# Pooling masks added under the scores by TensorE, and one slot of forty not computed, in a transformer block on one core

## The chip, the core and the metric

The program runs on one core of a Trainium2 chip. TensorE (PE) multiplies matrices out of SBUF into PSUM, VectorE (DVE) and ScalarE (ACT) do elementwise work, GpSimd (POOL) issues the gathers and scatters, and SyncE (SP) issues most plain transfers. Each engine runs its own stream of instructions in order, and semaphores tie the streams together. The metric is the device time of one execution in microseconds (us); lower is better.

## What is computed

Two layers are applied to x (8 sequences of 256 tokens, 256 channels): conditioning, a scan attention, a pooling by prompt type, a mixture of experts, an adapter, a quantized attention and two last projections. Two pieces matter here. The first is the pooling. Each sequence has one of three kinds, and the kind decides which positions l a position j may pool over:

```python
attn_in = jnp.tanh(jnp.einsum('bsd,da->bsa', hidden, W1) + b1)
scores = jnp.einsum('bsa,a->bs', attn_in, v)
prefix_m, postfix_m, cloze_m = l <= j, l >= j, l != j
mask = jnp.where(pt == 0, prefix_m[None], jnp.where(pt == 1, postfix_m[None], cloze_m[None]))
masked_scores = jnp.where(mask, scores[:, None, :], NEG_INF)
p = jax.nn.softmax(masked_scores, axis=-1)
cnt = jnp.sum(mask, axis=-1)
pooled = jnp.einsum('bjl,bld->bjd', p, hidden) / cnt[..., None]
```

The second is the mixture of experts on the pooled tokens: each of the 2048 tokens goes to the two best of 8 experts (`h * sigmoid(h) * (x @ w2) @ w3`, inner width 512), and a shared expert takes every token.

## The kernel before

**Tiles.** The 8 sequences make 4 tiles of 2 sequences (512 tokens). The first stages handle two tiles at a time as two streams: stream 0 lives in `arena` and `small_a`, stream 1 in `expert_w` (later `w_in`) and `small_b`. In each function the loop `for u, s in enumerate(streams)` runs the two streams one behind the other on each engine, so work of stream 1 queues behind the same step of stream 0. Each stream has four PSUM banks, `s.bank(0)` to `s.bank(3)`. For each of the two pairs of tiles, the program runs `condition`, `scan_attention`, `pool_prompt` and, on DVE, `route`; these are written out, not looped.

**Pooling (`pool_prompt`).** PE transposes x (line 1896) and multiplies it by W1 into bank 0 (line 1740, the line of the helper `add_up`). ACT copies the transposed rows (852) and takes the tanh (854). PE multiplies the tanh of the 512 tokens by v, broadcast over 128 columns (1903), so that every partition of bank 1 holds the scores of the stream's two sequences. DVE copies the kinds of the pair (1324), works out the counts in 12 small instructions (1328, 1330) and waits for the scores. Then, for each stream, it adds to the scores the three masks times the one-hot kind: three `scalar_tensor_tensor` for each of the two sequences, 512 elements wide (1342), into the SBUF tile `masked`, and it takes the four row maxima (1344). ACT takes four exponentials with their sums (858). DVE scales the weights (1347 to 1350). PE transposes them (1911), ACT copies (862), and PE multiplies them with the tokens; routing follows.

**Slots.** DVE sorts the tokens by expert into blocks of 128, the slots. Rounding each expert up to whole blocks gives `SLOTS = 2 * BLOCKS + NE`, 40 slots, in `SLOT_PAIRS` of 2. POOL scatters the token rows into `slot_in_scratch` (702). For slot k, PE turns the rows (`slot_turn`, 1978), multiplies by the two up weights of the slot's expert (`slot_up`), turns the gated values (`slot_turn_g`, 1993) and multiplies by the down weights (`slot_down`). A loop of 19 rounds with two slots each does, per slot, up of slot k, turn of g of slot k-1, up, turn of slot k+1, and down of slot k-1; behind it the last slot and the rest of the one before are written out. ACT takes a tanh (885), copies g (891), copies the result (895) and issues its store (897). Behind the slots the shared expert takes the fourth tile (`shared_up(3)`, `shared_down(3)`). SP's loads for the next layer and POOL's gathers of the slots' results (713) wait for the last stores.

**Last stages.** A loop over the two pairs runs `adapter`, `attention` and `last_ffn`.

## Time and profile before

| | us |
|---|---|
| median of 3 runs | 1346.42 |
| lowest and highest | 1345.52, 1346.81 |
| the profiled execution | 1344.91 |
| its span in the profile | 1343.0 |
| PE busy, share of the span | 1031.3 (77%) |
| DVE busy | 797.3 (59%) |
| ACT busy | 473.4 (35%) |
| POOL busy | 68.9 (5%) |

The rows further down come from that profiled execution, on the clock of its span. PE is the busiest engine, but stages differ: in the slot stage, from 640 to 852 us, PE is busy all the time, while in the two pooling stages, around 250 and 516 us, PE stands still for some 11 us each. A time of a stage must be read from the chain of waits in that stage, not from the shares. "PEclk" in a table of stretches is the clock that PE was granted: 1.00 is 2.4 GHz, 0.50 is 1.2 GHz. A matmul on f32 operands shows up as two records; one on bf16 operands as one. Ends of matmuls are modelled, so starts are the safer figures.

### The profile page before, as it was taken

How to read it: one execution, taken by the hardware profiler on the slowest of the kernel's cores; microseconds unless marked ns; L12 is line 12 of the kernel's file. 1: busy time of each engine (PE TensorE's matmuls, PEld its weight loads, DVE VectorE, ACT ScalarE, POOL GpSimd, SP SyncE). 2: the span in 40 equal slices, each digit the busy share in tenths (PEclk: the TensorE clock that was granted, in tenths of full speed). 3: DMA queues.
4: the chain of work that ended last, by engine and by line, in shares of the span. 5: the costliest groups of instructions: out<-in, count | busy, mean ns of one | idle time of the engine just before them, and what ended most of it. 6: DMA issues, size and time to landing. Idle time of an engine off the chain costs nothing.

```text
span 1343.0 us, 16428 instructions
## 1 busy us (share of the span) xinstructions
PE 1031.3 (77%) x5274; PEld 614.1 (46%) x5287; DVE 797.3 (59%) x1502; ACT 473.4 (35%) x804; POOL 68.9 (5%) x77
## 2 busy tenths in 40 slices
PE   3996775699967856997999999972599656259945
PEld 1682322366822323643666666541267434136633
DVE  4765996645459975332322332237967573887866
ACT  1314773322147833201222222202257711216751
POOL 0000000000000000071000000152000000000000
PEclk9997887789977877998999999976789976578977
DMA  6000000151320002072111111264000001000000
GB/s 239 1 1 1 0 1 0 63 180 40 142 94 0 1 1 79 16 296 84 43 47 47 43 45 45 88 186 124 3 1 2 1 23 43 0 1 2 2 1 32
DMA packets 37418, 67.68 MB, mean 50 GB/s; under 512 B 7481, under 2 KB 28002, under 8 KB 35810
## 3 DMA queue, kind: packets, MB, share of 16 engines
q1 hardware_dynamic: 27794, 45.27, 10.2%
q0 software_dynamic: 3792, 16.26, 3.2%
q10 hardware_dynamic: 5760, 5.25, 1.2%
q8 instruction: 39, 0.64, 0.2%
q14 instruction: 33, 0.27, 0.1%
HBM read 44.73 MB, written 22.02 MB: 50 GB/s over the span
## 4 chain that ended last, share of the span: by engine, by line
PE 58%; DVE 25%; issue 10%; ACT 5%; SPq 1%; DVEq 0%; DMA 0%; ACTq 0%
PE psum L1740 37%; PE psum L1793 4%; PE psum L2090 3%; PE psum L2102 3%; DVE expert_w L1210 2%; DVE arena L1210 2%; PE psum L1970 2%; PE psum L2120 1%; PE psum L1993 1%; SPq L537 1%; PE psum L2083 1%; ACT expert_w L943 1%; DVE arena L1296 1%; DVE expert_w L1296 1%; PE psum L1978 1%
## 5 line engine op out<-in xcount | busy, mean ns | idle before, releaser
L1740 PE MATMUL psum<-expert_w,arena 128*128 x640 | 221.7, 489 | 4.0 <-DVE arena L1500 2.3
L1740 PEld LDWEIGHTS psum<-expert_w,arena 128*128 128x128 f32 x640 | 116.0, 191 | 53.3 <-issue 45.2
L1491 DVE SCALAR_TENSOR_TENSOR arena<-arena,psum 128x512 f32<-128x512 f32 x40 | 27.5, 687 | 132.3 <-ACT arena L885 132.3
L2046 PE MATMUL psum<-ident_b,arena 128*128 128x128 bf16 x64 | 8.2, 308 | 99.2 <-DVE arena L1014 76.4
L1740 PE MATMUL psum<-arena,w_in 128*128 128x512 f32 (+1 forms) x72 | 51.7, 865 | 12.5 <-DVE arena L1284 12.5
L895 ACT ACTIVATE arena<-psum 128x256 f32<-128x256 f32 x40 | 15.3, 383 | 121.7 <-PE psum L1740 121.7
L2046 PEld LDWEIGHTS psum<-ident_b,arena 128*128 128x128 bf16 x64 | 6.2, 139 | 102.3 <-DVE arena L1014 77.7
L1740 PE MATMUL psum<-arena,expert_w 128*128 128x512 f32 (+1 forms) x112 | 44.5, 560 | 7.0 <-DVE arena L1678 3.9
L885 ACT ACTIVATE arena<-psum 128x512 f32<-128x512 f32 x40 | 23.9, 597 | 70.2 <-PE psum L1740 70.2
L1210 DVE SCALAR_TENSOR_TENSOR arena<-zpad_a,vecs,arena 128x512 f32<-128x512 f32 (+1 forms) x54 | 37.1, 738 | 18.4 <-ACT zpad_a L796 18.4
L1495 DVE SCALAR_TENSOR_TENSOR arena<-arena,psum 128x512 f32<-128x512 f32 x40 | 27.5, 687 | 33.3 <-PE psum L1740 33.3
L1740 PE MATMUL psum<-expert_w 128*128 128x256 f32 (+1 forms) x144 | 39.8, 428 | 4.1 <-DVE expert_w L1520 2.7
L1210 DVE SCALAR_TENSOR_TENSOR expert_w<-zpad_b,vecs,expert_w 128x512 f32<-128x512 f32 (+1 forms) x54 | 36.8, 739 | 9.3 <-ACT zpad_b L796 9.3
L1618 DVE TENSOR_REDUCE small_a<-psum 128x4 f32<-128x1024 f32 (+1 forms) x24 | 29.4, 1224 | 18.8 <-PE psum L2090 17.9
L1618 DVE TENSOR_REDUCE small_b<-psum 128x4 f32<-128x1024 f32 (+1 forms) x24 | 29.4, 1224 | 17.4 <-PE psum L2090 16.5
L1740 PEld LDWEIGHTS psum<-arena,w_in 128*128 128x128 f32 (+1 forms) x72 | 16.4, 246 | 44.8 <-issue 27.1
L1740 PEld LDWEIGHTS psum<-arena,expert_w 128*128 128x128 f32 x112 | 24.3, 221 | 26.0 <-issue 23.6
L1740 PE MATMUL psum<-expert_w,w_in 128*128 128x512 f32 (+1 forms) x72 | 36.1, 633 | 0.0
L1740 PEld LDWEIGHTS psum<-expert_w 128*128 128x128 f32 x144 | 27.0, 190 | 14.5 <-issue 8.4
L1470 DVE SCALAR_TENSOR_TENSOR arena<-arena,psum 128x512 f32<-128x512 f32 x16 | 11.0, 687 | 37.5 <-ACT arena L879 37.5
L943 ACT ACTIVATE arena<-psum,small_a 128x256 f32<-128x256 f32 x64 | 30.3, 474 | 4.7 <-ACT arena L951 2.3
L943 ACT ACTIVATE expert_w<-psum,small_b 128x256 f32<-128x256 f32 x64 | 30.3, 474 | 4.2 <-ACT expert_w L951 2.7
(551 smaller groups left out, 2212.1 us busy)
## 6 DMA issues: line engine op xcount, KB each, us to landing
expert_w<-in_expert_w POOLq DMA_DIRECT2D x5, 1536.0 KB, 13.3
expert_w<-in_expert_w SPq DMA_DIRECT2D x4, 1536.0 KB, 13.5
slot_in_scratch<-expert_w SPq DMA_DIRECT2D x1, 5120.0 KB, 19.1
arena<-slot_in_scratch SPq DMA_DIRECT2D x40, 128.0 KB, 2.0
slot_out_scratch<-arena ACTq DMA_DIRECT2D x40, 128.0 KB, 1.7
expert_w<-x_scratch SPq DMA_DIRECT2D x4, 512.0 KB, 5.4
expert_w<-in_cat_w SPq DMA_DIRECT2D x8, 256.0 KB, 3.7
x_scratch<-arena SPq DMA_DIRECT2D x3, 512.0 KB, 5.4
```

Source lines behind the costliest of these rows:

```text
L885: a(slot_h[q], psum[:, q, :], ACT.Tanh, scale=0.5).then_inc(slot_tanh.sem, 1)
L943: step(t, a(s.probs[bank][:, cols], s.bank(bank)[:, cols], ACT.Exp, bias=s.sm(320 + g.at + bank * g.per + j, 1)), probs_ready if end else ...
L1210: return step(t, v.scalar_tensor_tensor(acc, s.zpad[0:p, which, :, j:j + S], col("conv_k", TAPS * chunk + j, p), acc, ALU.mult, ALU.add), ...
L1296: step(t, v.tensor_tensor_scan(total[:, tokens], one.broadcast_to([P, S]), part[:, tokens], 0.0, ALU.mult, ALU.add), sums_ready if end els ...
L1491: v.scalar_tensor_tensor(slot_h[q], slot_h[q], 1.0, psum[:, q, :], ALU.add, ALU.mult) \
L1495: v.scalar_tensor_tensor(slot_g[q], slot_h[q], 0.5, psum[:, 2 + q, :], ALU.mult, ALU.mult) \
L1618: step(t, v.tensor_reduce(out=s.sm(320 + g.at, 2 * g.per), in_=s.bank(0, 2).rearrange("p a (j k) -> p (a j) k", j=g.per), axis=AX.X, op=AL ...
L1740: ins = mm(dst, lhs, rhs, start=k == 0, stop=k == len(pairs) - 1)
L1793: ins = mm(s.bank(c)[:, k * P:(k + 1) * P], s.scaled[d % 2][:, k, c * P:(c + 1) * P], powers[:, d, :], start=d == 0 and k == 0, stop=d == ...
L1970: ins = mm(psum[:, bank, :], down_weight(m, c), g_buf[:, m, :], start=m == 0, stop=m == FC - 1, skip_group_check=True)
L2090: ins = mm(s.bank(bank)[:, j * g.width:(j + 1) * g.width], s.q_t[lanes, four, g.s * P:(g.s + 1) * P], s.k_t[lanes, four, g.b * S:g.b * S + ...
L2102: ins = nc.tensor.transpose(streams[bank].bank(2)[:, k * P:(k + 1) * P], s.probs[bank][:, k * P:(k + 1) * P], w["ident"][:, :])
```

## The change

In the pooling, DVE multiplies a bf16 identity by each of the three one-hot kinds of each sequence (six diagonal matrices of 128x128 per stream, in the new tile `kinds`), before it works out the counts. PE waits for them and for the tanh, and then multiplies each diagonal by its mask, which adds the masks into banks 0 and 1 (three bf16 matmuls of 512 columns per sequence), and adds the scores on top, one f32 matmul of 512 columns per sequence. DVE takes the maxima from PSUM in one instruction per stream, and ACT reads the exponentials' input from PSUM. The six wide additions per stream and the tile `masked` are gone.

With tokens in whole blocks of 128 at most 39 slots can be filled (8 experts, 4096 picks), so the last slot is not computed: PE, DVE and ACT leave out its up, gate and down steps and its store. Its rows are still loaded and turned, since that sits in the loop.

```diff
-CHAIN = {"dve_1": 256, "act_1": 56, "dve_3": 178, "act_3": 66}
+CHAIN = {"dve_1": 254, "act_1": 56, "dve_3": 178, "act_3": 66}
...
-                self.masked = unit(3, 2).rearrange("p (g l) -> p g l", g=4)
+                self.kinds = unit(3).bitcast(BF16)[:, 0:BT * 3 * P].rearrange("p (b k n) -> p b k n", b=BT, k=3)
...
+        for late in (pe_up_late, h_tanh_late, h_read_late, g_ready_late, pe_down_late):
+            late.before -= 1
...
             for p in (0, 1):
-                pool.wait_ge(slot_stored[p].sem, slot_stored[p].at(SLOT_PAIRS, 0))
+                pool.wait_ge(slot_stored[p].sem, slot_stored[p].at(SLOT_PAIRS - p, 0))
...
                     for g in range(4):
-                        step(t, a(s.pool_w[:, g, :], s.masked[:, g, :], ACT.Exp, bias=s.sm(8 + g, 1),
+                        scores = s.bank(g // 2)[:, (g % 2) * S:(g % 2 + 1) * S]
+                        step(t, a(s.pool_w[:, g, :], scores, ACT.Exp, bias=s.sm(8 + g, 1),
...
-            slot_tanh_of(SLOT_PAIRS - 1, 1)
             slot_out_of(SLOT_PAIRS - 1, 0)
-            slot_out_of(SLOT_PAIRS - 1, 1)
...
                 for u, s in enumerate(streams):
                     for b in range(BT):
+                        for k in range(3):
+                            end = (b, k) == (BT - 1, 2)
+                            step(t, v.tensor_scalar(s.kinds[:, b, k, :], ident_b[:, :], s.sm(600 + 3 * b + k, 1), None, ALU.mult),
+                                 kinds_ready if end else None, wait=end)
...
-                    done = [None, None]
-                    for k in range(3):
-                        for b in range(BT):
-                            dst = s.masked[:, 2 * b:2 * b + 2, :]
...
-                            done[b] = step(t, v.scalar_tensor_tensor(dst, pool_mask[:, k, :, :], s.sm(600 + 3 * b + k, 1), src,
-                                                                     ALU.mult, ALU.add), wait=k == 2 and b == 1)
-                    step(t, v.tensor_reduce(out=s.sm(8, 4), in_=s.masked, axis=AX.X, op=ALU.max, negate=True), score_max)
+                    step(t, v.tensor_reduce(out=s.sm(8, 4), in_=s.bank(0, 2).rearrange("p b (j l) -> p (b j) l", j=2),
+                                            axis=AX.X, op=ALU.max, negate=True), score_max)
...
-            slot_gate(SLOT_PAIRS - 1, 1)
...
                 for u, s in enumerate(streams):
+                    pe.wait_ge(kinds_ready.sem, kinds_ready.at(t, 1, u))
                     pe.wait_ge(score_hid.sem, score_hid.at(t, 1, u))
-                    mm(s.bank(1), w["v_col"][:, 0:1].broadcast_to([HID, P]), s.score_h, start=True, stop=True) \
-                        .then_inc(pe_score.sem, 1)
+                    for b in range(BT):
+                        for k in range(3):
+                            mm(s.bank(b), s.kinds[:, b, k, :], pool_mask[:, k, :, :].rearrange("p j l -> p (j l)"),
+                               start=k == 0, stop=False, skip_group_check=True)
+                    for b in range(BT):
+                        rows = s.score_h[:, b * S:(b + 1) * S][:, None, :].broadcast_to([HID, 2, S])
+                        ins = mm(s.bank(b).rearrange("p (j l) -> p j l", j=2), w["v_col"][:, 0:1].broadcast_to([HID, P]), rows,
+                                 start=False, stop=True, skip_group_check=True)
+                    ins.then_inc(pe_score.sem, 1)
...
-            slot_step(SLOT_PAIRS - 1, 1, last=True)
-            slot_turn_g(SLOT_PAIRS - 1, 1)
-            slot_down(SLOT_PAIRS - 1, 1)
+            slot_turn_g(SLOT_PAIRS - 1, 0)
+            slot_down(SLOT_PAIRS - 1, 0)
```

DVE's order in the pooling of the first pair, before: `small_a` and `small_b` hold each stream's kinds, counts and maxima, and line 1342 is the addition of masks.

```order
178 L1328 TENSOR_SCALAR small_b<-pool_count,small_b 128x2
179 L1330 SCALAR_TENSOR_TENSOR small_b<-pool_count,small_b 128x2 x2
180 L1328 TENSOR_SCALAR small_b<-pool_count,small_b 128x2
181 L1330 SCALAR_TENSOR_TENSOR small_b<-pool_count,small_b 128x2 x2
182 L1342 SCALAR_TENSOR_TENSOR arena<-pool_mask,small_a,psum 128x512 x2
183 L1342 SCALAR_TENSOR_TENSOR arena<-pool_mask,small_a,arena 128x512 x4
184 L1344 TENSOR_REDUCE small_a<-arena 128x4
185 L1342 SCALAR_TENSOR_TENSOR expert_w<-pool_mask,small_b,psum 128x512 x2
186 L1342 SCALAR_TENSOR_TENSOR expert_w<-pool_mask,small_b,expert_w 128x512 x4
187 L1344 TENSOR_REDUCE small_b<-expert_w 128x4
```

The same place in the changed kernel (1332 is a diagonal, 1337 and 1339 are the counts):

```order
172 L1327 COPY small_a<-kind 128x6
173 L1327 COPY small_b<-kind 128x6
174 L1332 TENSOR_SCALAR arena<-ident_b,small_a 128x128 x6
175 L1332 TENSOR_SCALAR expert_w<-ident_b,small_b 128x128 x6
...
183 L1339 SCALAR_TENSOR_TENSOR small_b<-pool_count,small_b 128x2 x2
184 L1344 TENSOR_REDUCE small_a<-psum 128x4
185 L1344 TENSOR_REDUCE small_b<-psum 128x4
```

The twelve diagonals stand ahead of the counts, and behind the counts the two reductions follow each other with nothing between them. On PE, at the scores of the first pair, the difference is this (`v_col` is v; 1903 and 1911 are 1910 and 1919 in the changed kernel):

```order
 L1740 MATMUL psum<-expert_w,w 64x512 x2
-L1903 MATMUL psum<-arena,v_col 128x512
-L1903 MATMUL psum<-expert_w,v_col 128x512
-L1911 MATMUL psum<-ident,arena 128x128 x8
-L1911 MATMUL psum<-ident,expert_w 128x128 x8
+L1906 MATMUL psum<-pool_mask,arena 128x512 x6
+L1910 MATMUL psum<-arena,v_col 128x512 x2
+L1906 MATMUL psum<-pool_mask,expert_w 128x512 x6
+L1910 MATMUL psum<-expert_w,v_col 128x512 x2
+L1919 MATMUL psum<-ident,arena 128x128 x8
+L1919 MATMUL psum<-ident,expert_w 128x128 x8
```

One score matmul per stream has become six mask matmuls and two score matmuls. On ACT, behind the loop of the slots (its branch is the first row), before: 885 is a tanh, 891 the copy of g, 895 the copy of the result, 897 its store, and 879 belongs to the shared expert.

```order
331 L990 COMPARE_AND_BRANCH
332 L885 ACTIVATE arena<-psum 128x512
333 L891 ACTIVATE arena<-psum 128x512
334 L895 ACTIVATE arena<-psum 128x256
335 L897 DMA slot_out_scratch<-arena 128x256
336 L891 ACTIVATE arena<-psum 128x512
337 L895 ACTIVATE arena<-psum 128x256
338 L897 DMA slot_out_scratch<-arena 128x256
339 L879 ACTIVATE arena<-psum 128x512 x4
```

And in the changed kernel (896, 900, 902 and 884 are the same steps as 891, 895, 897 and 879):

```order
331 L995 COMPARE_AND_BRANCH
332 L896 ACTIVATE arena<-psum 128x512
333 L900 ACTIVATE arena<-psum 128x256
334 L902 DMA slot_out_scratch<-arena 128x256
335 L884 ACTIVATE arena<-psum 128x512 x4
```

The tanh, the second copy of g, the second copy of a result and its store are gone.

## Rows read from the trace of the kernel before

**Rows 1.** The page: chain that ended last, share of the span by engine.

```profile
PE 58%; DVE 25%; issue 10%; ACT 5%; SPq 1%; DVEq 0%; DMA 0%; ACTq 0%
```

**Rows 2.** Chain in order of time, first pair's pooling: start us, us, what.

```profile
250.07 4.07 DVE arena L1342 x6
...
255.42 4.07 DVE expert_w L1342 x6
...
259.51 1.23 DVE small_b L1344
...
260.82 0.61 ACT expert_w L858 x2
...
265.04 1.97 PE psum L1911 x8
```

**Rows 3.** Timeline, first pair: start us, us, engine, line, operation, tiles, count, idle before.

```profile
247.66 0.47 DVE L1330 SCALAR_TENSOR_TENSOR small_b<-pool_count,small_b 128x2 f32<-128x2 f32 x2
...
248.84 1.12 PE L1903 MATMUL psum<-arena,v_col 64*128 64x512 f32 x2
...
262.37 1.97 PE L1911 MATMUL psum<-ident,arena 128*128 128x128 f32 x8 [11.34 <-DVE arena L1350]
...
263.14 0.19 ACT L858 ACTIVATION_READ_ACCUMULATOR expert_w<-expert_w,small_b 128x1 f32 x1
...
266.80 4.88 PE L1740 MATMUL psum<-arena 128*128 128x256 f32 x16
```

**Rows 4.** The chain again, second pair's pooling.

```profile
515.28 1.06 PE psum L1903 x2
...
531.40 1.97 PE psum L1911 x8
```

**Rows 5.** Stretches: us, busy PE, PEld, DVE, ACT, POOL, PEclk, DMA share, GB/s.

```profile
244.00:252.00 8.00, 7.03 (x22) 2.37 (x20) 5.57 (x18) 4.69 (x5) 0.00 (x0) 1.00 0.57 197
252.00:263.00 11.00, 0.63 (x3) 0.63 (x4) 10.11 (x18) 4.48 (x15) 0.00 (x0) 0.51 0.00 0
...
640.00:852.00 212.00, 212.00 (x804) 131.33 (x803) 62.86 (x111) 52.91 (x109) 0.00 (x0) 1.00 0.14 44
```

**Rows 6.** Timeline, PE, attention: eight bf16 matmuls of 512 columns, and the next.

```profile
960.46 1.89 PE L1740 MATMUL psum<-arena,tern_qk 128*128 128x512 bf16 x8 [0.80 <-ACT arena L929]
962.18 1.89 PE L1740 MATMUL psum<-expert_w,tern_qk 128*128 128x512 bf16 x7
```

**Rows 7.** Timeline, end of the slot stage.

```profile
852.60 0.38 ACT L895 ACTIVATE arena<-psum 128x256 f32<-128x256 f32 x1 [3.02 <-PE psum L1740]
...
858.20 0.38 ACT L895 ACTIVATE arena<-psum 128x256 f32<-128x256 f32 x1 [2.80 <-PE psum L1740]
...
862.08 13.90 PE L1740 MATMUL psum<-arena,expert_w 128*128 128x512 f32 x32
...
865.34 1.05 POOL L713 DMA_INDIRECT expert_w<-slot_out_scratch,slots  x1 [253.79 <-DMA slot_out_scratch<-arena]
...
875.81 7.03 PE L1970 MATMUL psum<-arena,expert_w 128*128 128x512 f32 x16
```

**Rows 8.** Groups by form: busy us, mean ns of one, idle before.

```profile
L1344 DVE TENSOR_REDUCE small_a<-arena 128x4 f32<-128x1024 f32 x2 | 2.4, 1220 | 0.1
...
L1618 DVE TENSOR_REDUCE small_a<-psum 128x4 f32<-128x1024 f32 x16 | 19.6, 1224 | 12.7 <-PE psum L2090 12.4
...
L858 ACT ACTIVATE expert_w<-expert_w,small_b 128x256 f32<-128x256 f32 x8 | 4.1, 508 | 5.9 <-DVE small_b L1344 5.7
...
L943 ACT ACTIVATE expert_w<-psum,small_b 128x256 f32<-128x256 f32 x64 | 30.3, 474 | 4.2 <-ACT expert_w L951 2.7
...
L1577 DVE TENSOR_SCALAR expert_w<-ident,small_b 128x128 f32<-128x128 f32 x24 | 5.2, 281 | 0.2
```

**Rows 9.** The chain again: a pause of PE behind the first pair's routing.

```profile
287.30 2.81 issue
```

**Rows 10.** Stretches again: behind that pause, and in the middle of the attention.

```profile
290.00:291.00 1.00, 0.89 (x2) 0.30 (x3) 0.77 (x4) 0.00 (x0) 0.00 (x0) 0.50 0.84 278
...
993.00:1068.00 75.00, 68.54 (x806) 47.95 (x806) 50.47 (x64) 57.74 (x112) 0.00 (x0) 1.00 0.01 2
```

More of the change, by code:

```diff
@@ L392, in adaln_attention_ffn @@
         score_hid = signal("score_hid")
+        kinds_ready = signal("kinds_ready")
         pe_score = signal("pe_score")
@@ L627, in _ @@
             for p in (0, 1):
-                sp.wait_ge(slot_stored[p].sem, slot_stored[p].at(SLOT_PAIRS, 0))
+                sp.wait_ge(slot_stored[p].sem, slot_stored[p].at(SLOT_PAIRS - p, 0))
             sp.wait_ge(ids_in.sem, 16)
@@ L1326, in pool_prompt @@
                     for b in range(BT):
+                        for k in range(3):
+                            end = (b, k) == (BT - 1, 2)
+                            step(t, v.tensor_scalar(s.kinds[:, b, k, :], ident_b[:, :], s.sm(600 + 3 * b + k, 1), None, ALU.mult),
+                                 kinds_ready if end else None, wait=end)
+                for u, s in enumerate(streams):
+                    for b in range(BT):
                         cnt = s.sm(56 + 2 * b, 2)
@@ L1901, in pool_prompt @@
                 for u, s in enumerate(streams):
+                    pe.wait_ge(kinds_ready.sem, kinds_ready.at(t, 1, u))
                     pe.wait_ge(score_hid.sem, score_hid.at(t, 1, u))
-                    mm(s.bank(1), w["v_col"][:, 0:1].broadcast_to([HID, P]), s.score_h, start=True, stop=True) \
-                        .then_inc(pe_score.sem, 1)
+                    for b in range(BT):
+                        for k in range(3):
+                            mm(s.bank(b), s.kinds[:, b, k, :], pool_mask[:, k, :, :].rearrange("p j l -> p (j l)"),
+                               start=k == 0, stop=False, skip_group_check=True)
+                    for b in range(BT):
+                        rows = s.score_h[:, b * S:(b + 1) * S][:, None, :].broadcast_to([HID, 2, S])
+                        ins = mm(s.bank(b).rearrange("p (j l) -> p j l", j=2), w["v_col"][:, 0:1].broadcast_to([HID, P]), rows,
+                                 start=False, stop=True, skip_group_check=True)
+                    ins.then_inc(pe_score.sem, 1)
                 for u, s in enumerate(streams):
@@ L1958, in shared_up @@
                         pe.wait_ge(ready.sem, ready.at(t, m - 1))
+                    if (j, m) == (3, 0):
+                        pe.wait_ge(slot_t_ready.sem, slot_t_ready.at(SLOT_PAIRS, 0))
                     if (j, m) == (3, 1):
-                        pe.wait_ge(slot_out_ready.sem, slot_out_ready.at(SLOT_PAIRS, 0))
+                        pe.wait_ge(slot_out_ready.sem, slot_out_ready.at(SLOT_PAIRS - 1, 1))
                     add_up(psum[:, 5 + n % 2, :], [(up_weight(1, c, m), x[:, c, :]) for c in range(DC)]) \
@@ L2004, in slot_down, with slot_step @@
                     .then_inc(pe_slot_out.sem, 1)
-            def slot_step(i, k, last=False):
+            def slot_step(i, k):
                 slot_up(i, k, 0, pe_slot_h)
@@ L2010, in slot_step @@
                 slot_up(i, k, 1, pe_slot_u)
-                if not last:
-                    slot_turn(i, k + 1)
+                slot_turn(i, k + 1)
                 slot_down(i, k - 1)
```

7 lines of the change are left out of this document (2 added, 5 removed).

## Prediction, made before the changed kernel ran

> **What bounds the kernel now.** I read the page's chain of the work that ended last first. It lies on PE for 58% and on DVE for 25% [rows 1], so a removed DVE step pays only where DVE stands in that chain. The chain in order of time, in the window of the first pooling, answers that [rows 2]: from the first score matmul at 248.84 us [rows 3] it goes through the six mask additions of stream 0 and its reduction, then through those of stream 1, then through stream 1's exponentials on ACT and its scaling on DVE, and back to PE at 265.04. All that serial DVE work is in the chain, and the timeline shows its other side: PE stands still for 11.34 us before line 1911 [rows 3]. The second pair has the same chain, 515.28 to 531.40 [rows 4]. The other place is the slot stage, where the table of stretches has PE busy 212.00 of 212.00 us at full clock [rows 5], so PE work taken out shortens it one for one.
>
> **The pooling, before.** From the first score matmul at 248.84 [rows 3] to stream 1's transposes at 265.04 [rows 2] are 16.20 us per pair (16.12 in the second pair, whose chain takes up PE a little after the matmul's start).
>
> **The pooling, after.** I add up the new chain from the same start.
> - Masks: 12 bf16 matmuls of 512 columns. Eight such take 962.18 - 960.46 = 1.72 us at full clock [rows 6], 0.215 each, so 2.58 us. PE was at 1.00 over 244 to 252 [rows 5] and is busy right up to the masks, so full clock is the value I take; half clock would double it. Weights change with each matmul in rows 6 too, so their loads are in the 0.215. If they stuck out by 0.1 each, that would be 1.2 us more per pair.
> - Scores: 4 f32 matmuls of 512 columns, two records each. 32 such records take 875.81 - 862.08 = 13.73 us [rows 7], 0.429 each; 8 of them are 3.43 us. The moving operand here repeats a sequence's scores by a stride of nought; I take the same price.
> - From PE's last column to DVE's start: before, the two records that start at 248.84 fill 0.86 us, and DVE starts at 250.07 [rows 2, 3]: 0.37 us.
> - One reduction of 1024 elements: 1.22 from SBUF and 1.22 from PSUM [rows 8]. Stream 0's reduction runs while PE works for stream 1 and doesn't count. The page "VectorE: DVE Perf Modes" of the Trainium skill (section "The TRN2 errata") speaks against this part: it gives a PSUM source 120 fixed cycles where an SBUF source has 58. At its 0.96 GHz that is an estimated 0.06 us more per reduction, 0.13 us in all on the new chain; the two rows differ by 0.004 us, so the trace does not bear the rule out here.
> - Hand-over to ACT: stream 1's reduction starts at 259.51 and takes 1.23, its first exponential starts at 260.82 [rows 2]: 0.08.
> - Four exponentials with their sums: 260.82 to 263.33 [rows 2, 3], 2.51 us. From PSUM one takes 0.474 instead of 0.508 [rows 8], so 0.14 less: 2.37. The bounds are 2.37 and 2.51.
> - Hand-over, scaling on DVE and hand-over to PE: 263.33 to 265.04 [rows 2, 3], 1.71.
>
> The sum is 2.58 + 3.43 + 0.37 + 1.22 + 0.08 + 2.37 + 1.71 = 11.76 us, so a pair gains 16.20 - 11.76 = 4.44 us, and two gain 8.88.
>
> **What hides the rest.** The 12 diagonals stand ahead of the counts on DVE; the counts queue behind them, and PE waits for them. The nearest row has f32 ones: 24 fill 5.2 us, 0.22 each where they overlap, and one alone takes 0.281 [rows 8]. That is 2.6 us for 12; the bounds are nothing (bf16 might go by unseen) and 3.4 us (no overlap). DVE ended the counts at 247.66 + 0.47 = 248.13 [rows 3]; now at 250.7, at most 251.5. Stream 0's scores come at 248.84 + 3.01 + 0.37 = 252.2, so even the dear end is covered by 0.7 us. Without cover each us would cost a us. Stream 0 itself doesn't end last: its exponentials end at about 256.1, DVE is free of stream 1's reduction at 256.45, so its transposes start at about 258.1, and stream 1's at 248.84 + 11.76 = 260.6. Routing hangs behind PE's transposes of stream 1; the next pair's conditioning behind routing; and, in the second pair, the sort on DVE, POOL's scatters and SP's late loads of experts too. All of them shift together.
>
> **The slot.** Slot 39 loses its two ups, its gate, its turn of g, its down and its store, not the load and turn of its rows, which the loop keeps. ACT's copy of slot 37's result starts at 852.60, and that of slot 38's at 858.20 [rows 7]. Behind the first of these copies the changed kernel does for slot 38 what the old one did for slot 39 behind the second: issue of a store, copy of g, down, and `shared_up(3)`, which started at 862.08. So all that moves forward by 858.20 - 852.60 = 5.60 us. Counted on PE alone it is 8 records of 512 columns and 8 of 256, 3.43 + 1.72 = 5.2 without the turn of g, which is the lower bound. POOL's first gather waited until 865.34 for the last store to land [rows 7], and SP's loads for the adapter queue behind the same wait. Both waits are now for slot 38's store, which moves by the same 5.6, so neither becomes the bound.
>
> **The sum.** 8.88 + 5.60 = 14.48 us. The profiled execution took 1344.91, 1.5 below the median of the runs, so it would come to 1330.4; for the median I predict 1346.42 - 14.5 = **1331.9 us**, a ratio of 0.989.
>
> **The rivals.**
> - *PE keeps its full clock through the shorter pause.* The granted clock was 0.51 over 252 to 263, while PE stood still for 11.34 us [rows 3, 5]. Now it pauses from 254.9 to 258.1, 3.2 us. Against: a pause of 2.81 us at 287.30 [rows 9] was followed by 0.50 at 290 [rows 10]. If the clock stayed full, stream 1's transposes (1.97) would take half of that, and the 16 records of 256 columns behind them 3.44 instead of 4.88 [rows 3]: together 2.4 us a pair, 1329.5 with one and 1327.1 with both. "TensorE: Matmul & The Clock Gate" of the Trainium skill (Part 1) says that the throttled state is the default and that activity releases it. By that rule a shorter pause can only help.
> - *The new PE work is dearer, or half clock lasts longer behind the pause.* Weight loads that stick out give back 2.4 us in two pairs, and a clock that returns 3 us later behind each pause gives back another 1.5 each: 1334.3 to 1337.3. For it: behind the pause come short transposes with gaps between. Against: rows 6 are of nearly the masks' form.
> - *Mask and score matmuls at half clock.* They would cost 6.0 us more a pair, so the pooling would lose 1.6 a pair: 1346.4 - 5.6 + 3.2 = 1344.0, no change that can be measured. Against: 1.00 up to 252 [rows 5]. That the change doesn't do what it says (the last slot's work still runs) would give 1337.5; the order of instructions speaks against it.
> - *Slower than before.* From 993 to 1068 PE works 68.54 of 75 us at 1.00 [rows 10], and much the same in the second pair. All that work arrives 14.5 us earlier, at another phase of whatever sets the clock. Each us at 0.50 there costs about half a us, so if the clock came back late, it would decide from 14.5 us in each of the two stretches; at 25 us in each the time is 1331.9 + 25 = 1357. For it: the clock is at 0.50 in several other stretches. Against: PE leaves hardly a pause there, and three runs lie within 1.3 us though nothing ties them to a phase.
>
> **How the numbers follow.** The forecast, 1330 to 1334, has 0.59; full clock in one pair or both, 1327 to 1330, 0.19; dearer PE work or a slot that stays, 1334 to 1337.5, 0.15; no change to be measured 0.04; slower 0.03. The range from 1327 to 1337 leaves out little more than the last two. A measurement can tell about 0.2%, 2.7 us, from no change: faster by more has 0.93, within it 0.04, slower by more 0.03.
>
> **What would show it.** The masks' matmuls 0.215 apart; 11.8 us from the first of them (new line 1906) to stream 1's transposes (1919); DVE idle ahead of both reductions at 1344, which shows the diagonals hidden; exponentials at 0.47; the clock ahead of and behind line 1919; the first slot's turn 8.9 us earlier and `shared_up(3)` 14.5; and the stages behind it as long as before, to a us or two. The prediction is wrong if DVE still ends last between scores and exponentials for both streams, if those two starts don't move by 8.9 and 14.5, or if the last stages change in length.

## The result, and the profile after

| | before | after |
|---|---|---|
| median, us | 1346.07 (1345.52 to 1346.81, 4 runs) | 1326.67 (1323.75 to 1329.01, 4 runs) |
| ratio, 95% interval | | 0.9854 (0.9831 to 0.9878) |
| profiled execution's own time, span, us | 1344.91, 1343.0 | 1329.01, 1327.1 |

The change makes the kernel 19.4 us faster. The forecast was 14.5 us, and the time lies 0.3 us under the lower end of the range. Two things stand out already: the runs of after lie 5.3 us apart where those of before lay 1.3 apart, and the profiled one is the slowest of them.

**The pooling** did nearly what was forecast. This is the chain in order of time through the first pair's pooling of the changed kernel (start us, us, what), which answers to [rows 2]. Line 1906 are the masks, 1910 the scores, 1344 the reduction, 863 the exponentials, 1351 the scaling, 1919 the transposes.

```profile
251.26 1.40 PE psum L1906 x6
252.66 1.91 PE psum L1910 x4
254.57 1.40 PE psum L1906 x6
255.97 1.93 PE psum L1910 x4
...
257.99 1.24 DVE small_b L1344
...
259.31 0.57 ACT expert_w L863 x2
...
262.18 1.15 DVE expert_w L1351 x4
...
263.38 1.97 PE psum L1919 x8
265.35 18.90 PE psum L1740 x96
284.25 2.81 issue
```

DVE's additions are gone from it, and PE's masks and scores stand in their place. The timeline of the same stretch (start us, us, engine, line, operation, tiles, count, idle before) shows who waits now:

```profile
247.42 1.06 DVE L1332 TENSOR_SCALAR arena<-ident_b,small_a 128x128 bf16<-128x128 bf16 x6
...
248.52 1.06 DVE L1332 TENSOR_SCALAR expert_w<-ident_b,small_b 128x128 bf16<-128x128 bf16 x6
...
251.19 1.47 PE L1906 MATMUL psum<-pool_mask,arena 128*128 128x512 bf16 x6
...
254.68 1.23 DVE L1344 TENSOR_REDUCE small_a<-psum 128x4 f32<-128x1024 f32 x1 [2.00 <-PE psum L1910]
...
257.99 1.23 DVE L1344 TENSOR_REDUCE small_b<-psum 128x4 f32<-128x1024 f32 x1 [2.09 <-PE psum L1910]
```

DVE is idle for 2.00 and 2.09 us ahead of the two reductions, so the diagonals are hidden. From the first mask at 251.19 to stream 1's transposes at 263.38 are 12.19 us, against 16.20 from the first score matmul to the same transposes before [rows 2, 3]. The second pair's chain is much the same:

```profile
522.73 1.97 PE psum L1919 x8
```

It starts at 510.61, so it takes 12.12 us where it took 16.12 [rows 4]. A pair gains 4.0 us (4.4 were forecast).

**The clock behind the pooling** is better than before. Stretches of the changed kernel (us, busy PE, PEld, DVE, ACT, POOL, PEclk, DMA share, GB/s), and under them two of the kernel before:

```profile
252.00:263.00 11.00, 7.32 (x26) 2.97 (x23) 5.70 (x17) 5.34 (x18) 0.00 (x0) 0.93 0.16 49
261.00:268.00 7.00, 5.91 (x23) 4.97 (x23) 5.78 (x17) 2.69 (x5) 0.00 (x0) 0.53 0.01 2
268.00:284.00 16.00, 16.00 (x90) 14.34 (x89) 7.05 (x35) 3.07 (x3) 0.00 (x0) 0.99 0.24 98
288.00:291.00 3.00, 3.00 (x8) 1.14 (x7) 2.91 (x6) 0.00 (x0) 0.00 (x0) 1.00 1.04 347
```

```profile
263.00:280.00 17.00, 16.30 (x85) 14.52 (x84) 11.38 (x39) 4.42 (x6) 0.00 (x0) 0.80 0.16 63
290.00:293.00 3.00, 2.89 (x4) 0.75 (x4) 2.68 (x8) 0.00 (x0) 0.00 (x0) 0.50 0.96 324
```

The 96 matmuls behind the transposes take 18.90 us where they took 20.29, and behind the next pause PE goes on at 1.00 where it went on at 0.50. So PE's work moves forward by another 1.39 us ahead of that pause and by 1.55 us behind it. In the second pair the 96 matmuls take 18.95 us where they took 20.24, 1.29 less. Together that is 4.2 us.

Taken over all profiles of this case, those of the experiments below too, the 1.39 us come back wherever the pooling's pause wasn't filled with other work: from stream 1's transposes to the next pair's conditioning are 23.7 to 23.8 us with the new pooling and 25.1 to 25.2 with the old one. The 1.55 us are not always kept. From that conditioning to the second pooling the kernel before takes 225.1 us in this profile, but six of the eight such profiles with the old pooling take 222.0, and the two of the changed kernel 223.5 and 224.5.

**The slot stage** ends as forecast. The timeline of its end answers to [rows 7] (line 900 is the copy of a slot's result, 2003 the turn of g, 896 its copy):

```profile
843.38 0.60 PE L2003 MATMUL psum<-ident,arena 128*128 128x128 f32 x4
845.81 1.99 PE L1740 MATMUL psum<-expert_w,arena 128*128 x8 [1.83 <-ACT arena L896]
847.64 4.88 PE L1740 MATMUL psum<-arena,expert_w 128*128 128x512 f32 x11
```

```profile
843.58 0.38 ACT L900 ACTIVATE arena<-psum 128x256 f32<-128x256 f32 x1 [3.02 <-PE psum L1740]
...
850.84 1.05 POOL L717 DMA_INDIRECT expert_w<-slot_out_scratch,slots  x1 [249.27 <-DMA slot_out_scratch<-arena]
```

The first copy is 9.02 us earlier (852.60 to 843.58) and `shared_up(3)` 14.44 (862.08 to 847.64), so the slot's removal gives 5.42 us there (5.60 were forecast). POOL's first gather moved with it, from 865.34 to 850.84.

In this one execution that adds up. It lost 2.35 us in the start-up, ahead of anything that the change touches; it gained 4.01 + 4.00 us (pooling), 4.2 (clock behind it), 5.42 (slot) and 0.1 between; it lost 1.0 at the start of the slot stage (half clock at 613 to 619 us) and gained 1.4 in the last stages: 15.9 us of span. But this is the slowest of four runs. What makes the others up to 5.3 us faster isn't in this profile.

### The profile page after: what moved, and what is told of

Its sections match the earlier page's. It is cut to its first block, busy times and chain, and to the rows that moved or that the text cites. A ratio compares the mean times of both kernels' runs of the same rounds, so it can differ in the third digit from the quotient of the medians.

```text
span 1327.1 us, 16437 instructions
## 1 busy us (share of the span) xinstructions
PE 1031.4 (78%) x5298; PEld 610.5 (46%) x5299; DVE 783.9 (59%) x1500; ACT 471.6 (36%) x801; POOL 69.0 (5%) x77
## 4 chain that ended last, share of the span: by engine, by line
PE 58%; DVE 26%; issue 10%; ACT 5%; SPq 1%; DVEq 0%; DMA 0%; ACTq 0%
PE psum L1740 36%; PE psum L1793 4%; PE psum L2099 3%; PE psum L2111 3%; DVE expert_w L1213 2%; DVE arena L1213 2%; PE psum L1980 2%; PE psum L2129 1%; SPq L541 1%; PE psum L2003 1%; DVE arena L1299 1%; PE psum L2092 1%; DVE expert_w L1299 1%; ACT expert_w L948 1%; DVE arena L1292 1%
## 5 line engine op out<-in xcount | busy, mean ns | idle before, releaser
L1740 PE MATMUL psum<-expert_w,arena 128*128 x624 | 217.6, 492 | 4.2 <-DVE arena L1501 2.3
L1619 DVE TENSOR_REDUCE small_a<-psum 128x4 f32<-128x1024 f32 (+1 forms) x24 | 29.4, 1225 | 19.5 <-PE psum L2099 18.8
L1619 DVE TENSOR_REDUCE small_b<-psum 128x4 f32<-128x1024 f32 (+1 forms) x24 | 29.4, 1225 | 18.2 <-PE psum L2099 17.2
L1740 PEld LDWEIGHTS psum<-expert_w 128*128 128x128 f32 x144 | 27.0, 190 | 14.4 <-issue 8.4
```

The costliest lines, as they stand in the source:

```text
L1619: step(t, v.tensor_reduce(out=s.sm(320 + g.at, 2 * g.per), in_=s.bank(0, 2).rearrange("p a (j k) -> p (a j) k", j=g.per), axis=AX.X, op=AL ...
L1740: ins = mm(dst, lhs, rhs, start=k == 0, stop=k == len(pairs) - 1)
```

## Experiments

They ran in four groups, each on one chip with the kernel before beside it. Its median was 1344.58 us in the first group (`e1` to `e4`), 1343.39 in the second (`e5` to `e8`), 1344.39 in the third (`e9` to `e12`) and 1344.09 in the fourth (`e13`, `e14`). A gain given below is against the kernel before of the same group.

### The parts one by one

The first two kernels hold one part of the diff each. Only the pooling (all that the diff has on kinds, masks and scores; forty slots):

```
+ step(t, v.tensor_scalar(s.kinds[:, b, k, :], ident_b[:, :], s.sm(600 + 3 * b + k, 1), None, ALU.mult), ...)
...
+ mm(s.bank(b), s.kinds[:, b, k, :], pool_mask[:, k, :, :].rearrange("p j l -> p (j l)"), ...)
```

> The pooling part of the change alone; all forty slots are computed. My sum gave 8.9 us for it, and the whole change measured 19.4 at the median where 14.5 was forecast. Theory A (the clock: with a pause of PE of 3 us instead of 11 fewer and shorter half-clock stretches follow, in the pooling and behind it): this part alone gives the surplus too, 12 to 14 us faster than before. Theory B (the surplus sits in the last slot's removal or behind it): 8 to 9 us faster. The sum of the parts by either is 19.

Measured: 1334.59 us, ratio 0.9927 (0.9909 to 0.9945), so 10.0 us faster. Neither theory has that (12 to 14, or 8 to 9).

Only the slot (nothing of slot 39 is computed; the pooling is as before; these are its last lines on PE, the others are left out):

```
- slot_step(SLOT_PAIRS - 1, 1, last=True)
- slot_turn_g(SLOT_PAIRS - 1, 1)
- slot_down(SLOT_PAIRS - 1, 1)
+ slot_turn_g(SLOT_PAIRS - 1, 0)
+ slot_down(SLOT_PAIRS - 1, 0)
```

> The fortieth slot's removal alone; the pooling as before. Theory A: 5.4 us faster, the shift read at the end of the slot stage in the trace, and the last stages as long as before to 1 us. Theory B: 10 us faster.

Measured: 1329.24 us (1327.27 to 1330.71), ratio 0.9878 (0.9863 to 0.9893). **The slot's removal alone gives 15.3 us**, where its own work is 5.4; neither theory has that (5.4, or 10). The changed kernel once more:

> The changed kernel once more, for a second profile and more times. Its first four times spread over 5.3 us where before spreads over 1.3. Theory A: the median stays near 1326.7, the spread stays several us, and this profile has half-clock stretches of TensorE in other places than the first, with the time following their sum at about half a us per us. Theory C (start-up: the first profile began its work 2.3 us later than before's, so the loads at the start vary): the difference between the two profiles is there before 60 us of the span already.

Measured: 1323.41 us (1320.95 to 1326.31), ratio 0.984 (0.9823 to 0.9856), 21.2 faster. The parts alone sum to 25.3 us. They don't add. By the trace's record of the granted clock the first profile of the changed kernel has 335.2 us at half clock and this one 322.8, and their spans are 5.5 us apart, as theory A has it. Theory C is wrong for these two: the first mask starts at 251.19 and at 251.22 us.

The kernel before with idle matmuls in the pause of the pooling (48 and 4 of 128x512 bf16), so that PE doesn't stand still:

```
+ for _ in range(48 if u == 0 else 4):
+     mm(s.bank(2), ident_b[:, :], pool_mask[:, 0, :, :].rearrange("p j l -> p (j l)"), start=True, stop=True, ...)
```

> The kernel before, with 48 more bf16 matmuls of 512 columns in PE's pause of 11.3 us in each pooling and 4 in the short pause behind stream 0's transposes; their results are overwritten unread, nothing else changes. They keep TensorE at work while DVE adds the masks. Theory A: the clock stays at 1.00 through lines 1911 and 1740, which gives 2.4 us a pair, and with other half-clock stretches behind it 4 to 7 us in all. Theory B or C: within 1 us of before, since PE was waiting there.

Measured: 1341.03 us (1339.01 to 1342.33), ratio 0.9978 (0.9968 to 0.9988). The clock behind that pause is worth 3.6 us in the total. That is more than B and C allow and a little under A's 4 to 7. It is real, but it doesn't explain the slot.

### Where the slot's surplus lies

The profile of the slot-only kernel has a shift of 6.0 us at the first adapter transposes (888.24 us before, 882.26 here). Then come the same instructions. Before:

```profile
888.24 1.97 PE L2021 MATMUL psum<-ident,expert_w 128*128 128x128 f32 x8 [5.40 <-DVE expert_w L1516]
...
895.48 3.78 PE L2031 MATMUL psum<-expert_w,ones 1*128 1x512 f32 x4
899.19 3.78 PE L2035 MATMUL psum<-ident,arena 128*128 128x128 f32 x16
```

Slot only:

```profile
882.26 1.97 PE L2022 MATMUL psum<-ident,expert_w 128*128 128x128 f32 x8 [5.37 <-DVE expert_w L1517]
...
889.50 2.23 PE L2032 MATMUL psum<-expert_w,ones 1*128 1x512 f32 x4
891.65 2.05 PE L2036 MATMUL psum<-ident,arena 128*128 128x128 f32 x16
```

The stretches tell why. Before, and then slot only:

```profile
887.00:897.00 10.00, 7.19 (x18) 4.92 (x19) 5.22 (x12) 0.95 (x2) 4.77 (x5) 0.51 0.65 222
897.00:904.00 7.00, 7.00 (x22) 4.92 (x21) 0.00 (x0) 0.00 (x0) 3.36 (x4) 0.50 0.30 88
```

```profile
880.00:890.00 10.00, 6.18 (x17) 4.59 (x18) 6.21 (x15) 0.40 (x1) 4.21 (x5) 0.50 0.73 242
890.00:900.00 10.00, 8.63 (x45) 6.26 (x44) 3.02 (x10) 0.84 (x3) 6.36 (x8) 1.00 0.26 80
```

In both, PE waits 5.4 us for DVE before line 2021, and the clock falls to half in that wait. By the trace's record of the granted clock it falls, in the kernel before, 1.1 us ahead of the transposes and stays low for 17.1 us; in the slot-only kernel it falls 2.5 us ahead and stays low for 10.2. The wait and the work are the same. Only where the fall lies against them differs. That is worth 3.7 us by the end of stream 0's adapter. The attention gives 2.2 more, and the end of the pair takes them back. The second pair then runs its adapter fast as well, before and slot only:

```profile
1124.94 3.78 PE L2031 MATMUL psum<-expert_w,ones 1*128 1x512 f32 x4
1128.65 3.78 PE L2035 MATMUL psum<-ident,arena 128*128 128x128 f32 x16
```

```profile
1115.26 1.99 PE L2032 MATMUL psum<-expert_w,ones 1*128 1x512 f32 x4
1117.18 2.05 PE L2036 MATMUL psum<-ident,arena 128*128 128x128 f32 x16
```

By the starts of the two pairs' first transposes, the first pair takes 229.5 us before and 225.8 here, the second 225.3 and 220.9. From line 2021 to the end the slot-only kernel takes 446.6 us and the kernel before 454.7.

The two profiles of the changed kernel differ in the same way, with the same code. The first, and the one of the repeated run:

```profile
881.02 3.78 PE L2040 MATMUL psum<-expert_w,ones 1*128 1x512 f32 x4
884.72 3.78 PE L2044 MATMUL psum<-ident,arena 128*128 128x128 f32 x16
```

```profile
882.14 2.27 PE L2040 MATMUL psum<-expert_w,ones 1*128 1x512 f32 x4
884.34 2.05 PE L2044 MATMUL psum<-ident,arena 128*128 128x128 f32 x16
```

From line 2030 to the end they take 453.3 and 446.7 us (a text below has 455.5 for the first, which these rows don't give). That gave the theory that the next runs test: the last stages can run in two or more ways of unlike length, and the point at which they begin, against the fall of the clock, picks one (the texts below call it P, position). The rival S says that something of the slot's own brings the surplus.

### Moving the last stages on purpose

Idle matmuls on PE between the last slot product and `shared_up(3)` move everything behind them and leave the wait as it is. Three in the kernel before, five in the slot-only one, one in the changed one:

```
+ for _ in range(3):
+     mm(psum[:, 7, :], w["ident"][:, :], pooled_of[3][:, 0, :], start=True, stop=True, ...)
  shared_up(3, range(FC))
```

> The kernel before (forty slots, pooling as it was), with three idle 128x512 float32 matmuls of the shared product's shape (0.43 us each in rows 7, 1.3 us together) on TensorE between the last slot product and the shared product of the last group. Nothing of the computation is left out. Theory P (position): what the last stages cost hangs on where they begin against the moments at which the granted clock may change, and 1.3 us moves the kernel before to the place that the thirty-nine-slot kernel had; it then pays 1.3 us and gains about 8 behind the first adapter transposes: about 1337.9 us against 1344.6, and the first two adapter steps of 4 and 16 matmuls take 2.2 and 1.9 us in its profile instead of 3.7 and 3.6. Theory S (structure): the surplus of the slot's removal comes from something that the fortieth slot did itself (its rows, its stores, its gathers); then work added in its place only costs, about 1345.9 us, and the two steps keep 3.7 and 3.6 us.

> Only thirty-nine slots, the pooling as before, and five such idle matmuls (2.15 us) ahead of the last group's shared product. Theory P: the position of the last stages goes back to that of the kernel before, so the 2.15 us cost about 10: 1339.4 us against the 1329.2 without them, with 3.7 and 3.6 us for the two adapter steps. Theory S: they cost what they take, 1331.4 us, and the two steps keep 2.2 and 1.9 us.

> The changed kernel with one idle matmul (0.43 us) in the same place. In the two profiles of the changed kernel the last stages took 455.5 us and 446.8 us, with the first adapter transposes 1.1 us later against the clock's changes in the second. Theory P: 0.43 us moves the slower kind of execution towards the quicker one, so that the runs lie together near the quicker end, about 1322, or stay mixed at 1320 to 1330; a median below the 1323.4 of the changed kernel is possible though work was added. Theory S: 1323.8 us, as spread as without it.

Measured: 1343.17 us (1340.48 to 1345.93), 1337.52 (1336.52 to 1338.28) and 1323.09 (1320.28 to 1327.04). Such a matmul took two records of 0.43 us, not one, so the moves were twice as long as meant and ended elsewhere. This row of the five is from the slot-only kernel:

```profile
858.30 4.46 PE L2221 MATMUL psum<-expert_w,ident 128*128 128x512 f32 x10
```

By the profiles the five moved the transposes by 4.2 us; the gain fell from 15.3 to 5.9 us, so they cost 9.4. The three moved them by 2.2 and cost nothing. S wants 4.3 and 2.6 and is wrong in both, but P's numbers were for other places. In both profiles the clock falls just as the transposes begin, a third way, with 447.9 and 452.4 us from there to the end. The single matmul in the changed kernel cost what it takes (20.3 us of gain, against 21.2), and its runs stayed as spread, which both theories allow.

Then the same with finer steps, `psum[:, 7, 0:P]` and `w["ident"]` as both operands: six of them in the kernel before, nine in the slot-only one.

> The kernel before with six idle 128x128 float32 matmuls (about 0.23 us each by the adapter's transposes and products, 1.4 us together) between the last slot product and the last shared product. The idle matmuls of 128x512 in the first two delay runs took 0.86 us each, twice what was reckoned, so that those runs put the last stages at other places than meant; this one aims at the right place. The first adapter transposes begin 1.1 us after the fall of the clock in the kernel before and 2.6 us after it in the kernel with thirty-nine slots. Theory P (position): with 1.4 us more they begin 2.5 us after it, the half clock there lasts as in the thirty-nine-slot kernel, and the two adapter steps of 4 and 16 matmuls take 2.2 and 1.9 us instead of 3.7 and 3.6: about 1337 us where the kernel before has 1343 to 1345, though work was added. Theory S (structure): 1345 to 1346 us, steps unchanged.

> Thirty-nine slots, pooling as before, nine such idle matmuls (about 2.1 us) in the same place. Theory P: the first adapter transposes go from 2.6 us after the fall of the clock to 1.2 us after a later one, as in the kernel before; the two steps take 3.7 and 3.6 us, the time is 1329.2 + 2.1 + 8.2 = 1339.5 us. Theory S: 1331.3 us and the two steps keep 2.2 and 1.9 us. The run with 4.3 us of idle matmuls had 1337.5.

Measured: **1336.84 us** (1335.14 to 1338.42), ratio 0.9954 (0.9939 to 0.9969), for the first. The kernel before gets 7.5 us faster by useless work that moves its transposes by 1.2 us (the forecast on record was 1337). Its profile:

```profile
889.63 1.97 PE L2021 MATMUL psum<-ident,expert_w 128*128 128x128 f32 x8 [5.31 <-DVE expert_w L1516]
...
896.86 2.35 PE L2031 MATMUL psum<-expert_w,ones 1*128 1x512 f32 x4
899.14 2.05 PE L2035 MATMUL psum<-ident,arena 128*128 128x128 f32 x16
```

And 1338.78 us (1335.98 to 1341.52), ratio 0.9968 (0.9956 to 0.998), for the second: idle work that moves the transposes by 1.9 us takes the slot-only kernel's gain from 15.3 to 5.6 us (forecast 1339.5 us), and its steps are slow again:

```profile
887.50 3.78 PE L2032 MATMUL psum<-expert_w,ones 1*128 1x512 f32 x4
891.21 3.78 PE L2036 MATMUL psum<-ident,arena 128*128 128x128 f32 x16
```

Both signs came out, each within 1 us of P's number. S, which had 1345 to 1346 and 1331.3 us, is refuted. What stays open is why the kernel before nearly always runs the long way though nothing in the code ties it to the clock; that was not tried. The profiles show this much: PE does not come to a stage at just any moment of the clock. In the sixteen profiles the first score or mask of the first pooling starts anywhere from 247.7 to 253.5 us, yet always 16.7 to 17.3 us behind the end of the last spell of half clock.

Over the profiles whose wait wasn't filled, sorted by how far ahead of the first transposes the clock fell:

| fall ahead of the transposes, us | from the transposes to the end, us | profiles |
|---|---|---|
| 0.9 to 1.3 | 453.3 to 455.0 | before, before warmed, after, after warmed (below), slot only + 9 |
| 2.2 to 2.5 | 445.4 to 446.7 | after again, slot only, after + 1, before + 6 |
| 3.3, or just as they begin | 447.9 to 452.5 | pooling only, slot only + 5, before + 3 |

("+ 9" and the like: with so many idle matmuls.) The first fall alone doesn't settle the time: the two profiles in which it comes just as the transposes begin differ by 4.5 us. The second pair has two ways of its own. In the four profiles of the middle row its adapter meets a spell of 23.9 us at half clock, and the pair takes 219.1 to 220.9 us; in all others, those with filled waits too, the spell is 34.1 us and the pair takes 224.2 to 225.5.

### Filling the waits

If the fall is due to the wait, then work in the wait should take it away. 22 idle matmuls of 128x128 behind `shared_down(3)` (5.1 us, in the 5.4 us wait), in the changed kernel and in the kernel before:

```
  shared_down(3)
+ for _ in range(22):
+     mm(psum[:, 5, 0:P], w["ident"][:, :], w["ident"][:, :], start=True, stop=True, ...)
```

> The changed kernel with 22 idle 128x128 float32 matmuls (about 5.1 us) behind the last shared product, in the 5.4 us in which TensorE waits for VectorE before the first adapter transposes (rows like those at 882.8 to 888.2 us of the kernel before). The wait stays; only TensorE works in it. Theory P, with the pause as what brings the half clock: the clock stays full through the first adapter steps, the slow kind of execution (1326 to 1329) vanishes for the first pair, and the median falls to 1316 to 1320. If the half clock comes from something else: unchanged, 1323 to 1324, or some tenths more if the idle work overruns the wait.

> The kernel before with the same 22 idle matmuls in its 5.4 us wait. Theory P: the half clock of the first adapter steps goes, 1343.4 falls to 1335 to 1339, and the distance to the changed kernel with the same filling is the sum of the direct parts (14.5 by the prediction's sum, with the pooling's clock up to 18). Theory S: 1343 to 1344 us.

Measured: 1319.79 us (1319.07 to 1323.28), ratio 0.9836 (0.9814 to 0.9858), for the changed kernel, and 1337.87 (1335.95 to 1347.17), ratio 0.9969 (0.9951 to 0.9987), for the other. Both lie in P's ranges. The changed kernel's timeline and stretch:

```profile
865.82 5.07 PE L2231 MATMUL psum<-ident 128*128 128x128 f32 x44
871.34 1.09 PE L2030 MATMUL psum<-ident,expert_w 128*128 128x128 f32 x8 [0.44 <-DVE expert_w L1517]
873.99 1.99 PE L1740 MATMUL psum<-arena,expert_w 128*128 128x256 f32 x8 [1.56 <-DVE arena L1521]
```

```profile
873.00:893.00 20.00, 16.09 (x80) 11.58 (x80) 8.15 (x25) 3.47 (x6) 15.37 (x15) 1.00 0.42 131
```

The 22 matmuls are 44 records, and PE waits only 0.44 us behind them. The transposes take 1.09 us and not 1.97, the next product 1.99 and not 3.78. DVE's part of the wait is untouched. From the first transposes to the end are now 446.5 us in the changed kernel (453.3 or 446.7 without the filling) and 446.9 in the kernel before (454.7). With the wait filled in both, the two kernels lie 18.1 us apart. This is the fastest version of all, with a gain of 24.6 us where the changed kernel had 21.2, though the intervals of the two ratios overlap.

The last run of this kind asks whether the slot is worth only its own work once the first of these places is gone. The slot-only kernel with the wait filled:

> Thirty-nine slots, pooling as before, with the 22 idle matmuls in the wait before the first adapter transposes. The kernel before with the same filling had 1337.9 us, the thirty-nine-slot kernel without it 1329.2. Theory P: with the wait filled the first adapter steps run at full clock in both, so that the slot's removal is worth 5.5 us here, with 2 either way from the second pair's position: 1330.5 to 1334.5 us. So filling that wait should bring this kernel nothing or cost it some us, where it brought the kernel before 6.5. Theory S (the slot carries 15 of its own): 1322.6 us.

Measured: 1328.84 us (1326.52 to 1331.04), ratio 0.9886 (0.9866 to 0.9906). The gain is 15.3 us, the same as without the filling, where the filling brought the kernel before 6.5; so far P holds. But against the kernel before with the same filling the slot's removal is worth 8.8 us (15.3 less 6.5), not 5.5, and the median lies under P's range. In this profile the clock dips for a few us in the first adapter all the same:

```profile
889.00:893.00 4.00, 4.00 (x18) 3.55 (x17) 0.00 (x0) 0.00 (x0) 3.03 (x3) 0.57 0.28 98
971.00:975.00 4.00, 4.00 (x26) 3.11 (x26) 3.15 (x4) 1.51 (x2) 0.00 (x0) 0.57 0.00 0
```

The second of these is the attention's dip. It takes 10 us in the kernel before with the filling and 3 here: another place where position decides. Which of the many short pauses ahead of it sets that was not tried. The second pair shows why the filling brought nothing here. It made the first pair 5.0 us shorter (225.8 to 220.7), but without it this kernel had run the second pair the short way, and with it it ran the long one (220.9 to 224.6).

### The pause of the pooling

Idle matmuls in it in the changed kernel (12 and 4 of 128x512 bf16, as above), alone and with the adapter's wait filled:

> The changed kernel with idle matmuls of 128x512 bfloat16 (0.215 us each) in the pause between the scores and the transposes of the pooling: twelve for the first stream, four for the second. The pause stays, but TensorE works in it. If the half clock behind the pause (261.5 to 268.3 us of the changed kernel's first pair) is due to the pause, the stretch from the first transposes to the second pair's first fourier step gets 1 to 1.7 us shorter a pair; if the masks or something else bring it, nothing changes there. The total may move by up to 8 us more either way through the position of the last stages (Theory P), so that this run is read by its stretches; without Theory P the total is 1320 to 1323.

> The changed kernel with both fillings: idle matmuls in the pooling's pause (12 and 4 of 128x512 bfloat16) and the 22 in the wait before the first adapter transposes. The first brought 0.7 us a pair in its stretch, the second took the median from 1323.4 to 1319.8. If the two add: about 1318.4 us, 1316 to 1321 with the second pair's position. If position is all that counts and the first filling only moves it: anywhere in 1316 to 1326.

Measured: 1322.76 us (1317.56 to 1330.99), ratio 0.9855 (0.9821 to 0.9889), and 1322.44 us (1316.66 to 1324.64), ratio 0.9842 (0.9825 to 0.986). The first one's chain:

```profile
261.13 1.09 PE psum L1922 x8
262.22 19.08 PE psum L1740 x96
281.30 2.81 issue
```

The transposes take 1.09 us instead of 1.97, so the pause does bring the fall; but the half clock comes back later, and the 96 matmuls take 19.08 instead of 18.90. That leaves 0.7 us in either pair, less than the 1 to 1.7 expected. In both profiles the second pair's conditioning and scan are shorter, too, so that from the first pooling to the second are 256.3 us and not 259.4 or 260.3. It does not show in the totals (gains of 20.6 and 21.7 us). The first of the two runs its last stages the long way in its profile (453.6 us), and its six runs lie 13.4 us apart. The two fillings together are not faster than the adapter's alone, so they did not add.

## Why the prediction was wrong

- **Bound, and the removed DVE work: right.** The chain ran over DVE's additions, and their removal moved PE's transposes.
- **Masks and scores: the prices right, the joints left out.** The masks start 0.216 us apart (0.215 in the sum), and score records with nothing new between them 0.43 apart, as in the sum, so the moving operand with a stride of nought costs nothing more. What the sum lacks is some 0.1 us around each change between the two: 0.31 us from a stream's last mask to its first score record, 0.53 from that to the next, and 0.52 from the last to the other stream's masks. From the first mask to DVE's start are 257.99 - 251.19 = 6.80 us, not 6.38.
- **Reduction, exponentials, hand-overs: right** (1.24, then 2.40 for four exponentials, 0.474 and 0.475 us each). The sum of 11.76 became 12.19 (12.12 from the chain's own start), so two pairs gave 8.0 and not 8.9.
- **Diagonals hidden: right.** All twelve took 2.2 us (247.42 to 249.58), where 2.6 were reckoned.
- **PSUM as source: right.** 1224 and 1225 ns for the reductions, as in [rows 8]. (The 0.13 us that the prediction works out beside it count two reductions, and only one is in the chain; the sum uses neither.)
- **Slot: right,** 5.42 us at `shared_up(3)` against 5.60. `shared_up(3)` starts 14.4 us earlier (14.5 forecast), the first slot's turn 10.0 (8.9 forecast, with nothing for the clock or the start-up).
- **The direct parts** so come to 8.0 + 5.4 = 13.4 us, 1.1 less than forecast. The gain was 19.4, and 21.2 in the repeated run.
- **The clock: this is the step that failed.** The sum put nothing for it. Its sentences are that all stages behind "shift together", and that the last stages are "as long as before, to a us or two". A shift of the work changed where the clock's falls met it, in two places.
- **Behind the pooling.** The transposes did run at half clock (1.97 us), as the sum had them; but the spells at 279.6 to 283.0 us and, as [rows 10] show, at 290 were gone. That is 4.2 us in the profile, of which the start of the slot stage took 1.0 back. It is near the 4.8 of the rival with both pairs (which with one pair had 0.19), but it came later behind the pause than the rival said. The argument against that rival, the half clock behind the pause of 2.81 us, was itself one of the spells that went: the clock behind one pause hangs on the clock and work ahead of it, too. What the prediction cites there from "TensorE: Matmul & The Clock Gate" of the Trainium skill (Part 1), that activity releases the throttle, agrees in sign: behind the shorter pause the 96 matmuls took 18.90 us and not 20.29.
- **In the last stages.** The sentence held in the first profile (453.3 us from line 2030 to the end, 454.7 before) and missed by 8 in the second (446.7). The prediction named another phase of the clock only as a way to be slower, in the middle of the attention, and held against it that three runs lay within 1.3 us. That they agree shows no more than that the kernel before mostly runs in one of the ways. The slot-only kernel lies in the short way in its profile, and the changed kernel's profiles in either.

So of the 19.4 us, 13.4 are removed work, and the other 6.0 are what the forecast put at nothing. In its two profiles the changed kernel starts the first adapter transposes 14.5 and 13.3 us earlier than the kernel before, close to the removed work, though it began the first pooling 2.4 us later in both. The last stages then give 1.4 and 8.0 us. The first of these is the slowest of its four runs and the second the median of its five. Most of the surplus at the median therefore seems to be position in the last stages; the exact shares are not shown, as only profiled executions can be read this way. What position can do there is shown by the runs with idle work: it is 8.1 of the slot-only kernel's surplus of 9.9 us, and 1.2 us of useless work give it to the kernel before as well. For this reason the parts don't add: alone, each moves the last stages to a place of its own. A range for such a kernel has to hold the other way too, some 8 us from the first.

## What to carry to other kernels

Where a profile shows the granted clock falling in a wait that comes up again and again, the stages behind that wait are not a constant that shifts: read how far ahead of the next PE work the clock falls, and take a second profile of the same kernel before calling a difference of half a per cent an effect of the change. Run a control that only moves the stages (a us or two of idle matmuls ahead of the wait); if useless work makes the kernel faster, position is part of your gain. Cheap work in the wait itself, where its length is known and PE has nothing else, took the fall away here and kept the wait, but the stages behind it then took a way of their own. And compare a stretch over several profiles before giving it a price: the 1.55 us behind the pooling's pause still stand at the second pooling against two profiles with the old pooling, and are gone against the six others.

## What the runs showed of the hardware

That the same instructions, behind the same 5.4 us wait, run for 10 us or for 17 us at half clock was not expected, nor that a move of 1.2 us takes off 7.5. The stages ahead of the first pooling, which are the same code in all these kernels, also differed by up to 5.8 us between profiles (247.7 to 253.5 us). "TensorE: Matmul & The Clock Gate" of the Trainium skill (Part 1) says that what gates the clock runs free and is not reset when a kernel starts, so that a kernel meets it at different points from run to run; the two profiles of the changed kernel agree (a fall 1.3 and 2.4 us ahead of the same transposes). The same section puts the clock's ramp at less than 1% of a typical kernel's span; here the place of one fall in the middle of the kernel makes 8 us of 1340, 0.6%, as much as the direct gain of the pooling. Filling a pause doesn't always pay: in the adapter it brought the changed kernel 3.4 us and the kernel before 6.5, the slot-only kernel nothing, and in the pooling 0.7 us a pair, of which the totals show nothing.
